# Constant-table products placed in TensorE's waits in layers L1 to L3 of a four-layer graph network

**Profile.** The page is one execution under the profiler, slowest core; times in us unless marked ns, Lnnn a source line. Parts: engine busy times, 40 slices in busy tenths (PEclk is TensorE's granted clock), DMA queues, the critical chain, the costliest instruction groups (busy, mean ns, idle before and its releaser), DMA issues. The chain is left out here.

```text
span 3085.4 us, 45879 instructions
## 1 busy us (share of the span) xinstructions
PE 1872.0 (61%) x11008; PEld 1629.7 (53%) x11008; DVE 2158.4 (70%) x12407; ACT 812.4 (26%) x3204; POOL 255.3 (8%) x367
## 2 busy tenths in 40 slices
PE   5777777777777777600000031386878878779777
PEld 5666666666666666600000020265667667667666
DVE  6777777777777777799999999675454454454453
ACT  1111111112222222220000010153434435435434
POOL 0000000000000000032232230021010010010010
PEclk9888898889999999955555555688889889889888
DMA  0000000000000000010000000011000000000000
GB/s 24 1 1 1 1 1 1 1 1 1 1 1 1 1 1 1 1 46 0 1 0 1 1 1 1 7 54 55 1 14 11 2 14 10 3 14 10 3 7 7
DMA packets 23034, 23.04 MB, mean 7 GB/s; under 512 B 1584, under 2 KB 19664, under 8 KB 22736
## 3 DMA queue, kind: packets, MB, share of 16 engines
q1 hardware_dynamic: 20304, 13.15, 1.5%
q0 software_dynamic: 2560, 8.39, 0.8%
HBM read 13.15 MB, written 8.39 MB: 7 GB/s over the span
## 5 line engine op out<-in xcount | busy, mean ns | idle before, releaser
L273 PE MATMUL bank<-const 128*128 128x128 f32 x2816 | 425.1, 288 | 0.0
L273 PEld LDWEIGHTS bank<-const 128*128 128x128 f32 x2816 | 385.4, 206 | 0.0
L323 PE MATMUL bank<-Qp,const 128*128 128x128 f32 x512 | 130.1, 337 | 301.7 <-DVE Qp L471 301.6
L726 DVE SCALAR_TENSOR_TENSOR q<-rec,nb,q 128x14 f32<-128x14 f32 (+1 forms) x1270 | 277.0, 257 | 0.0
L323 PEld LDWEIGHTS bank<-Qp,const 128*128 128x128 f32 x512 | 79.7, 196 | 352.1 <-DVE Qp L471 352.1
L1458 ACT ACTIVATE gate<-bank,gbias 128x128 f32<-128x128 f32 (+3 forms) x576 | 209.0, 432 | 177.7 <-PE bank L1413 136.9
L722 DVE RECIPROCAL rec<-q 128x14 f32<-128x14 f32 (+1 forms) x1270 | 247.2, 236 | 11.8 <-DVE q L726 1.4
L351 ACT ACTIVATE nrm<-nx,tiny 128x1 f32<-128x1 f32 x256 | 75.4, 294 | 644.3 <-DVE nx L421 644.3
L833 PE MATMUL bank<-tq,const 128*128 128x1 f32 x2 | 0.6, 362 | 367.1 <-DVEq L913 367.1
L317 PE MATMUL bank<-R,A 128*128 128x128 f32 x1280 | 222.6, 314 | 0.7 <-DVE A L507 0.4
L317 PEld LDWEIGHTS bank<-R,A 128*128 128x128 f32 x1280 | 198.9, 228 | 3.1 <-DVE A L507 3.0
(11 more groups left out here) (370 smaller groups left out, 4550.4 us busy)
## 6 DMA issues: line engine op xcount, KB each, us to landing
xnext<-in_x SPq DMA_DIRECT2D x16, 256.0 KB, 3.5
x_scratch<-x1out POOLq DMA_DIRECT2D x16, 256.0 KB, 3.6
xin<-x_scratch SPq DMA_DIRECT2D x16, 256.0 KB, 2.8
out<-yout POOLq DMA_DIRECT2D x16, 256.0 KB, 2.8
const<-in_consts SPq DMA_DIRECT2D x1, 1495.5 KB, 6.4
adjN<-in_adj SPq DMA_DIRECT2D x1, 256.0 KB, 6.6
wqkv<-in_L_gnn_Wqkv SPq DMA_DIRECT2D x1, 192.0 KB, 7.5
W<-in_L_gnn_W SPq DMA_DIRECT2D x2, 64.0 KB, 3.5
```

What stands on the lines that cost most here:

```text
L273: mm(banks[7][:, 0, 0:P], ones, ident1, start=True, stop=True)
L323: mm(pG[:, own], ones, Qp[:, own], start=True, stop=True).then_inc(h_g, 1)
L726: done[side] = ch.mark(v.scalar_tensor_tensor(q[:, r, 0:points], rec[:, side, 0:points], nb2[:, max(r, r + side):max(r, r + side) + 1], q[ ...
```

**Timings so far.**

- median of 3 runs: 3087.7 us (3087.53 to 3089.22)
- the profiled execution: 3087.03 us, its span 3085.4 us
- PE busy: 1872.0 us (61%)
- DVE busy: 2158.4 us (70%)
- ACT busy: 812.4 us (26%)
- 2386 to 3085 us of the span: PE, DVE, ACT busy: 562.72, 341.21 and 300.41 of 699 us
- mean granted clock in that stretch: 0.88
- PE waits, 2260 to 3076 us, seven iterations: for `x1out` before L1379: 38.3 us, 7 times, longest 5.5
- the same, for the exponentials before L1364: 38.1 us, 28 times, longest 1.9
- the same, for `hcur` before L1415: 32.8 us, 21 times, longest 2.0
- the same, for `zt` before L1341: 25.4 us, 7 times, longest 3.6

**Reference program.**

```python
x = _layernorm(x + _L0_gnn_ref(x, adj, Wqkv, Wo))            # causal attention with adj added to the scores
x = _layernorm(x + _L1_gnn_ref(x, adj, W1, b1, W2, b2))      # U.T x, two linear layers, U back; U = eigenvectors of L_norm(adj)
x = _layernorm(x + _L2_gnn_ref(x, adj, W, b_lin, b))         # h = xW+b; softmax(h h.T * adj, zeros masked) h + b
x = _layernorm(x + _L3_gnn_ref(x, adj, Wg0, bg0, Wg1, bg1, Wih, Whh, bih, bhh))
# L3: two graph convolutions with relu, then for p in 1..4 an LSTM over windows of p nodes;
#     its last state replaces node p-1 of each window:
for p in range(1, 5):
    wins = h[:, :nw * p, :].reshape(Bv * nw, p, Hd)
    last = _lstm_last(Wih[p - 1], Whh[p - 1], bih[p - 1], bhh[p - 1], wins)
    h = h.at[:, idx, :].set(last.reshape(Bv, nw, Hd))
```

**Patch.** A helper `keep_warm(bank, calls)` issues products of a 128 by 128 table of ones with a 128 by 256 part of the unit matrix into a PSUM bank that is about to be overwritten. Nothing reads the results. It is called before the waits for `x2` and `x3` (six and nine calls for the first group, one for the second), before the wait for `ex` of the first batch element of each group (four calls), and in the LSTM before the wait for `hnew` in the first step of p = 2, 3 and 4 (two calls for each group). For p = 3 and 4 these two calls first wait until ScalarE has read the F gate of the step before from the bank. That makes 37 calls per iteration.

```diff
+                    def keep_warm(bank, calls):
+                        for _ in range(calls):
+                            mm(bank[:, 0, :], ones, ident[:, 0, :], start=True, stop=True)
@@ L2, transposes of the normalised input
                     for g in range(G):
+                        keep_warm(banks[4 * g], 6 if g == 0 else 1)
                         after("x2", g)
@@ L2, transposes of the probabilities
                         for b in range(PB):
+                            if b == 0:
+                                keep_warm(banks[4 * g + 1], 4)
                             after("ex", g, PB, b)
@@ L3, transposes of its input
                     for g in range(G):
+                        keep_warm(banks[4 * g], 9 if g == 0 else 1)
                         after("x3", g)
@@ LSTM
                             if n == 0:
                                 after("hc", g)
                             else:
+                                if j == 0:
+                                    if n > 1:
+                                        pe.wait_ge(S["gact"], gate_count(it, n - 1, g, 2))
+                                    keep_warm(banks[4 * g + F_], 2)
                                 pe.wait_ge(S["hnew"], it * G * NL + (n - 1) * G + g + 1)
```

**Predicted.** PE pauses for VectorE and ScalarE, then resumes at half clock while they wait for it. Terms 0.94 + 0.60 + 2.00 − 0.07 = 3.47 us an iteration, 27.8 over eight, gave 3060.0 us; range 3051 to 3071.

**After the run.** The kernel now needs 0.97% less time.

The changed kernel takes 3056.17 us (median of four runs, 3053.9 to 3060.01), the kernel before 3087.61 us (four runs, 3081.82 to 3089.22). The ratio is 0.9903 with a 95% interval of 0.9886 to 0.9920. The profiled execution took 3054.94 us, its span 3053.3 us.

The account below looks back on a forecast made before the run.

Parts of the forecast that it names:

- L2's input: Seven calls around the wait for L2's normalised rows: covered, work behind at full clock, gain 0.94 us an iteration.
- softmax: Eight calls in the softmax waits: products with h may start at full clock, gain 0.60 us, ends 0 and 1.28.
- L3's input: Ten calls around the wait for L3's normalised rows: transposes and Wg products at full clock, gain 2.00 us.
- LSTM: Twelve calls at p = 2, 3, 4: gain 0.83, losses 0.10 and 0.80, sum a loss of 0.07 us.
- transposes as idle time: Rival: transposes count as idle, the clock falls under L3's Wg products, the 2.00 us go; 3076 us, 5%.
- The slower one: Rival: LSTM second pairs cost up to 1.76 us three times, no gain at the gates; 3102 us, 5%.
- That the clock is not what the end waits for: Rival: VectorE or ScalarE absorb the earlier results and the LSTM cancels; 3087 us, 3%.

Follow-up runs that it names:

- e8: e1 plus three calls ahead of the softmax's last wait (second group, second batch element): 3036.76 us, ratio to the kernel before 0.9840.
- e9: e8 with about half the calls at each place, none for the second group at L2's and L3's input: 3054.45 us, one run.
- e1: Changed kernel with only the first group's calls kept in the LSTM, the second group's pairs removed: 3040.1 us, ratio to the kernel before 0.9849.
- e5: Changed kernel with four calls instead of two for the second group in the LSTM at p = 2, 3 and 4: 3078.07 us, one run.
- e4: Changed kernel with each call made of four transposes of a constant table instead of one 256-column product: 3058.32 us, one run.
- e2: Changed kernel without any of the twelve LSTM calls: 3058.21 us, ratio to the kernel before 0.9903.
- e3: Changed kernel with only the twelve LSTM calls, those at L2's input, softmax and L3's input removed: 3090.31 us, one run.

**Why the prediction was right.**

The predicted time was 3060.0 us and 3056.17 was measured; the sum for the loop was 27.8 us, and 27.6 was measured in the traces. That the two agree to 0.2 us is in part luck, as two terms erred in opposite directions. By its terms, from the rows of before and the sixth iteration of the changed kernel:

| term | forecast, us | measured, us | how |
|---|---|---|---|
| L2's input | 0.94 | 0.92 | from its first transpose to the scores: 4.47 before (2740.11 to 2744.58), 3.55 after (2718.72 to 2722.27) |
| softmax | 0.60 (0 to 1.28) | 1.11 in seven iterations, none in one | products with h to L3's first transpose: 10.41 before (2758.00 to 2768.41), 9.30 after (2735.69 to 2744.99) |
| L3's input | 2.00 | 1.98 | second group's transposes to the adjacency products: 4.32 before, 2.34 after (2746.24 to 2748.58) |
| LSTM | −0.07 | −0.31 | p = 2: 4.42 to 3.68; p = 3: 7.10 to 7.28; p = 4: 2.79 to 3.66 |

The mechanism was right at each place: PE's work behind the wait passes at full clock, and the other engine that sat idle there gets its data earlier. The two terms worked out from rows of the same shape at full clock came within 0.02 us.

Two terms were mis-sized, and nearly cancelled. First, the softmax: I took the middle between "falls always" and "never", because the last wait there stays empty for 1.85 us. It fell in one iteration of eight. With calls in this wait it never fell (e8 and e9, sixteen iterations); with the wait empty it fell in six of eight in e1 and e5, with the same code in the softmax. That speaks for this wait as a condition of the fall, but it does not decide alone, since e4 never fell with the same 1.85 us empty. The rows of before could not have told this share; the range from 0 to 1.28 held it, and the middle was too low. Second, the LSTM: I had 2.71 us for the twelve gate instructions at full clock, from the pace within a long row; e1 shows 2.79 to 2.83, since the first one after a wait takes some 0.1 longer. Three times 0.09 is 0.27, about the 0.24 that this term is off. At p = 4 the clock was worth nothing. The twelve gates there took 2.79 us before and in e1, but before only their last third lay in the half-clock stretch (2821.9 to 2825.3). The sixteen strided products behind them are the better witness, 3.62 us before and after. Windows, kernel before, those sixteen products:

```profile
2822.79:2826.41 3.62, 3.62 (x17) 3.53 (x17) 0.79 (x3) 0.89 (x4) 0.00 (x0) 0.67 0.00 0
```

The granted clock is 0.67 there and 1.00 in the changed kernel (2797.80 to 2801.42). So with 128 columns at stride 4 something else than the clock sets the pace, at either level.

The four terms add up to 3.70 us where the period shrank by 3.59; the missing 0.1 lies between the first adjacency products and the LSTM, 8.87 us before and 8.95 after. The distance from 3060.0 to 3056.17 has the size of what lies ahead of the loop, 4.5 us in the two traces.

Of the rivals, transposes as idle time fell with e4. The slower one, second pairs that pass at half clock, did not come about: they pass at full clock, 0.86 us each in the changed kernel and again in e5. That the clock is not what the end waits for is refuted by the periods. But a part of that rival was nearer than I had it: the LSTM does cancel, 58.09 us against 57.75 before, and e2 and e3 show that its calls, as they stand, bring nothing.

What stays open is which state of the iteration decides whether a softmax with one empty wait falls. The shares differ between kernels whose softmax is the same (1 of 8 in the changed kernel, 6 of 8 in e1 and e5, 8 of 8 in e2), and with a fill of nearly the same length made of transposes it was 0 of 8. The iteration's own work does not settle it. In the changed kernel the third and the fourth iteration have the same waits and the same starts to 0.02 us up to the products with h, and the fourth fell. Nor does a fall begin at a fixed instruction: before the change the softmax's stretch began 28.0 to 28.2 us into each iteration from the second on, but in e1 between 30.8 and 34.1 us. What is left is when an iteration comes, which the length of those ahead of it sets; that is an inference, and no run here varies it alone.

**What to carry to other kernels.**

Filling a wait with throwaway products pays where the work behind the wait runs at half clock in the trace, another engine sits idle for it, and the fill ends before the wait does. Put the fill only where the engine's own order has a wait: the second group's pairs stood where there is none, cost 0.87 us each, and leaving them out was worth 2.6 us in an iteration without a fall (2.0 on the mean), beside 3.6 for the whole change. Price each place by the difference between two rows of one shape at the two levels of the clock, and look at the pace of what follows, since work that the clock does not speed up, here the strided products of p = 4, is not worth holding it for. Count the falls over many iterations and kernels before you call a place held: the same softmax fell in one, in six and in all of eight iterations.

**What the runs showed of the hardware that was not expected.**

- Strided float32 input product instructions took 0.226 us each at full clock with 256, 170 and 128 columns alike, at strides 2, 3 and 4. Contiguous ones, from other tiles, took 0.22 with 256 columns (sixteen in 3.53), 0.145 with 170 (sixteen in 2.32) and 0.113 with 128 (sixteen in 1.81). So stride 2 cost next to nothing and stride 4 doubled the time. Sixteen strided ones of 128 columns took 3.62 us with the granted clock at 0.67 as at 1.00.
- Transposes alone, 36 in 4.09 us as the fill, held the full clock as well as products did, in all eight iterations.
- The periods of the kernel before agree within 0.2 us over six iterations, in spite of six falls in each; those of e1, with one place left weak, are 109.9 us without a fall and 110.8 to 111.2 with one, and its falls begin at changing places.
- The part of the program ahead of the loop, the same in all these kernels, ended between 2134.1 and 2146.3 us. So two single runs can differ by up to 12 us for this reason alone, while the periods without a fall repeat to 0.04 us.
